# A layer kernel on eight cores: gate work by chunk, a folded second norm, and fewer ScalarE drains

## The edit

There are three parts. The scan, the sigmoid of h and the two multiplies are done for each chunk inside the loop of the gate products, and the first W_out product waits for the chunks one by one. The second layernorm and the first rmsnorm are folded into one scale and bias: the mean square of y is computed as VE * exp(-ln(VE + eps1)) from the variance VE, and `tmstage` is written straight from x, while y is written later, after the evictions of q. And the drains between the ScalarE instructions of most loops are taken out; one drain at the end of a loop stays in most of them.

```diff
@@ gate products, per chunk mc (f_sv, f_bv, then new code) @@
                     last_s = s.activation(out=bvxu[...], in_=bkb[:, :], func=AF.Sigmoid, ...)
-                    s.drain()
                     last_s = s.activation(out=ybuf[...], in_=bkv[:, :], func=AF.Tanh, ...)
...
                     tok[("bv", t, mc)] = s_ve.n
+                    v.drain()
+                    v.tensor_tensor_scan(
+                        hv[:, mc * 512:(mc + 1) * 512],
+                        acomb[:, mc * 512:(mc + 1) * 512],
+                        bvxu[:, mc * 512:(mc + 1) * 512],
+                        hcar[:, mc:mc + 1], OP.mult, OP.add)
+                    v.drain()
+                    r = v.tensor_copy(hcar[:, mc:mc + 1],
+                                      hv[:, mc * 512 + 511:mc * 512 + 512])
+                    s_ve.inc(r)
+                    tok[("scanc", t, mc)] = s_ve.n
                 block.vector(f_bv)
+                def f_gsc(s, t=t, mc=mc):
+                    s.wait_ge(s_ve.h, tok[("scanc", t, mc)])
+                    last_s = s.activation(out=bvxu[:, mc * 512:(mc + 1) * 512],
+                                 in_=hv[:, mc * 512:(mc + 1) * 512],
+                                 func=AF.Sigmoid)
+                    s_se.inc(last_s)
+                    tok[("gsigc", t, mc)] = s_se.n
+                block.scalar(f_gsc)
+                def f_gvc(v, t=t, mc=mc):
+                    v.wait_ge(s_se.h, tok[("gsigc", t, mc)])
+                    v.drain()
+                    v.tensor_tensor(acomb[:, mc * 512:(mc + 1) * 512],
+                                    hv[:, mc * 512:(mc + 1) * 512],
+                                    bvxu[:, mc * 512:(mc + 1) * 512], OP.mult)
+                    v.drain()
+                    r = v.tensor_tensor(ln1g[:, mc * 512:(mc + 1) * 512],
+                                        hv[:, mc * 512:(mc + 1) * 512],
+                                        acomb[:, mc * 512:(mc + 1) * 512], OP.mult)
+                    s_ve.inc(r)
+                    tok[("gc", t, mc)] = s_ve.n
+                block.vector(f_gvc)
...
-            def f_scan(v, t=t, hv=hv):    # all 8 chunks; f_gs and f_gv after it go too
...
@@ product with W_out @@
-                        pe.wait_ge(s_ve.h, tok[("g", t)])
-                        pe.wait_ge(s_ve.h, tok[("bv", t, NCH - 1)])
+                        pe.wait_ge(s_se.h, tok[("bvs", t, NCH - 1)])
...
                     for kc in range(NCH):
+                        if mc == 0:
+                            pe.wait_ge(s_ve.h, tok[("gc", t, kc)])
@@ second layernorm @@
+                last_s = s.activation(out=sstat[:, S_T1:S_T1 + 4], in_=sstat[:, S_LA:S_LA + 4],
+                             func=AF.Exp, scale=cpf2[:, C2_N1:C2_N1 + 1])
...
+                r = v.tensor_tensor(sstat[:, S_T1:S_T1 + 4], sstat[:, S_VE:S_VE + 4],
+                                    sstat[:, S_T1:S_T1 + 4], OP.mult)
...
+            def f_r3p(s, t=t):            # R3 = exp(-0.5 * ln(T1 + eps2)), 4 columns
+            def f_r23(v, t=t):            # R23 = R2 * R3, SU2 = -M * R23, 4 columns
+            def f_w(s, t=t, xv=xv):
...
+                    last_s = s.activation(out=tmstage[:, b * 1024:(b + 1) * 1024],
+                                 in_=xv[:, b * 1024:(b + 1) * 1024],
+                                 func=AF.Identity,
+                                 scale=sstat[:, S_R23 + b:S_R23 + b + 1],
+                                 bias=sstat[:, S_SU2 + b:S_SU2 + b + 1])
...
-            block.scalar(f_y)             # y, now after the evictions of q (f_qe) and ahead of zb
-            def f_ys(s, t=t):             # squares of y, their sum, tmstage = y * scale
```

More of the change, by code:

```diff
@@ L114, in build_program @@
     C2_BUP, C2_BD, C2_BG = 0, 16, 17
-    C2_E1, C2_E2, C2_NH, C2_ID, C2_Q8 = 18, 19, 20, 21, 22
+    C2_E1, C2_E2, C2_NH, C2_ID, C2_Q8, C2_N1 = 18, 19, 20, 21, 22, 23
     S_S1, S_S2, S_M, S_VE, S_R1, S_NMR = 0, 4, 8, 12, 16, 20
     S_SY2, S_R2, S_NM2 = 24, 28, 32
+    S_LA, S_T1, S_R23 = 24, 56, 60
     S_SU2, S_R3 = 36, 40
@@ L461, in build_program @@
                 block.scalar(f_al)
-            if t == 0:
-                dump("d_al", acomb[:, :], s_se, tok[("al", 0, NCH - 1)])
             for mc in range(NCH):
@@ L515, in f_bv @@
                     tok[("bv", t, mc)] = s_ve.n
-                block.vector(f_bv)
-            if t == 0:
-                dump("d_bv", bvxu[:, :], s_ve, tok[("bv", 0, NCH - 1)])
-            def f_scan(v, t=t, hv=hv):
[L521 to L564, removed]
@@ L565, in build_program @@
-            block.vector(f_gv)
+                    if t == 0 and mc == 0:
+                        v.wait_ge(s_gp.h, 1)
+                    v.drain()
[7 more added lines that the diff above has]
+                                      hv[:, mc * 512 + 511:mc * 512 + 512])
@@ new lines, in build_program @@
+                block.scalar(f_gsc)
[11 more added lines that the diff above has]
+                    tok[("gc", t, mc)] = s_ve.n
+                    if mc == NCH - 1:
+                        tok[("g", t)] = s_ve.n
@@ L567, in build_program @@
+                block.vector(f_gvc)
+            if t == 0:
+                dump("d_bv", bvxu[:, :], s_ve, tok[("scanc", 0, NCH - 1)])
+                dump("d_h", hslot[:, :], s_ve, tok[("scanc", 0, NCH - 1)])
             for mc in range(NCH):
@@ L696, in f_l2rs @@
                 s.wait_ge(s_ve.h, tok[("ln2ve", t)])
-                s.activation(out=sstat[:, S_R2:S_R2 + 4], in_=sstat[:, S_VE:S_VE + 4],
+                s.activation(out=sstat[:, S_LA:S_LA + 4], in_=sstat[:, S_VE:S_VE + 4],
                              func=AF.Ln, bias=cpf2[:, C2_E1:C2_E1 + 1])
                 s.drain()
-                last_s = s.activation(out=sstat[:, S_R2:S_R2 + 4], in_=sstat[:, S_R2:S_R2 + 4],
+                s.activation(out=sstat[:, S_R2:S_R2 + 4], in_=sstat[:, S_LA:S_LA + 4],
                              func=AF.Exp, scale=cpf2[:, C2_NH:C2_NH + 1])
+                last_s = s.activation(out=sstat[:, S_T1:S_T1 + 4],
+                             in_=sstat[:, S_LA:S_LA + 4],
+                             func=AF.Exp, scale=cpf2[:, C2_N1:C2_N1 + 1])
                 s_se.inc(last_s)
@@ L707, in f_nm2 @@
                 v.wait_ge(s_se.h, tok[("ln2r", t)])
-                if True:
-                    v.drain()
-                r = v.scalar_tensor_tensor(
+                v.drain()
+                v.scalar_tensor_tensor(
                     sstat[:, S_NM2:S_NM2 + 4], sstat[:, S_M:S_M + 4], -1.0,
                     sstat[:, S_R2:S_R2 + 4], OP.mult, OP.mult)
+                v.drain()
+                r = v.tensor_tensor(sstat[:, S_T1:S_T1 + 4], sstat[:, S_VE:S_VE + 4],
+                                    sstat[:, S_T1:S_T1 + 4], OP.mult)
                 s_ve.inc(r)
@@ L715, in build_program @@
             block.vector(f_nm2)
-            def f_y(s, t=t, xv=xv):
+            def f_r3p(s, t=t):
                 s.wait_ge(s_ve.h, tok[("nm2", t)])
-                s.wait_ge(s_ve.h, tok[("bv", t, NCH - 1)])
+                s.activation(out=sstat[:, S_R3:S_R3 + 4], in_=sstat[:, S_T1:S_T1 + 4],
+                             func=AF.Ln, bias=cpf2[:, C2_E2:C2_E2 + 1])
+                s.drain()
+                last_s = s.activation(out=sstat[:, S_R3:S_R3 + 4],
+                             in_=sstat[:, S_R3:S_R3 + 4],
+                             func=AF.Exp, scale=cpf2[:, C2_NH:C2_NH + 1])
+                s_se.inc(last_s)
+                tok[("r3p", t)] = s_se.n
@@ new lines, in build_program @@
+            block.scalar(f_r3p)
+            def f_r23(v, t=t):
+                v.wait_ge(s_se.h, tok[("r3p", t)])
+                v.drain()
+                v.tensor_tensor(sstat[:, S_R23:S_R23 + 4], sstat[:, S_R2:S_R2 + 4],
+                                sstat[:, S_R3:S_R3 + 4], OP.mult)
+                v.drain()
+                r = v.scalar_tensor_tensor(
+                    sstat[:, S_SU2:S_SU2 + 4], sstat[:, S_M:S_M + 4], -1.0,
+                    sstat[:, S_R23:S_R23 + 4], OP.mult, OP.mult)
+                s_ve.inc(r)
+                tok[("r23", t)] = s_ve.n
@@ L720, in f_y @@
+            block.vector(f_r23)
+            def f_w(s, t=t, xv=xv):
+                s.wait_ge(s_ve.h, tok[("r23", t)])
+                s.wait_ge(s_pe.h, tok[("ln1T", t, NCH - 1)])
+                if t > 0:
+                    osem, oval = tok[("out", t - 1, 1)]
+                    s.wait_ge(osem.h, oval)
                 for b in range(NBLK):
-                    last_s = s.activation(out=ybuf[:, b * 1024:(b + 1) * 1024],
+                    last_s = s.activation(out=tmstage[:, b * 1024:(b + 1) * 1024],
@@ L722, in f_y @@
                                  in_=xv[:, b * 1024:(b + 1) * 1024],
                                  func=AF.Identity,
[L724 to L728, removed]
-            block.scalar(f_y)
-            if t == 0:
-                dump("d_y", ybuf[:, :], s_se, tok[("y", 0)])
@@ L733, in f_ys @@
```

(21 more changed lines are left out.)

## What the kernel has to compute

```python
x = x + attn(layernorm(x))          # seq_preln layer
x = x + ffn(layernorm(x))

def attn(x):                        # a gated recurrence over time
    xp = silu(x @ W_in.T)
    alpha = sigmoid(xp @ W_alpha.T + b_alpha)
    bv = sigmoid(xp @ W_beta.T + b_beta) * tanh(xp @ W_v.T + b_v)
    h_t = alpha_t * h_{t-1} + bv_t  # scan over the 4096 tokens
    return (h * silu(h)) @ W_out.T

def ffn(y):                         # y is the output of the layernorm
    r = rmsnorm(y, gamma1)
    q = r @ Wq + bq                 # 16 heads of 64
    k, v = split((r @ Wdown + bdown) @ Wup + bup)
    u = y + softmax(q k / 8 over the heads of one token) v @ Wo + bo
    h2 = rmsnorm(u, gamma2)
    gate = softmax(h2 @ Wg + bg)    # 8 experts, all of them computed
    return u + sum_e gate_e * (h2 @ We[e])
```

## Baseline

| | value |
|---|---|
| median of 2 runs | 4433.07 us (4430.04 to 4436.1) |
| profiled execution: its time, its span | 4431.05 us, 4429.5 us |
| PE busy | 2521.9 us (57%) |
| DVE busy | 1287.2 us (29%) |
| ACT busy | 1235.5 us (28%) |
| chain that ended last: PE, ACT, DVE, DMA | 44%, 18%, 13%, 13% |
| mean granted TensorE clock, all cores | 0.729 to 0.736 of full speed |

### Its profile

One profiled execution on the slowest core, in us unless ns is written; L12 is line 12 of the kernel. 1 busy time (PEld: TensorE's weight loads), 2 busy tenths in 40 slices (PEclk: granted clock), 3 DMA queues, 4 the chain that ended last, 5 costly groups with the idle time before them and its releaser, 6 DMA issues.

```text
span 4429.5 us, 39494 instructions; the slowest of 8 cores (4404.7 to 4429.5 us)
## 1 busy us (share of the span) xinstructions
PE 2521.9 (57%) x12352; PEld 1184.3 (27%) x12352; DVE 1287.2 (29%) x1752; ACT 1235.5 (28%) x2466; POOL 107.6 (2%) x128
## 2 busy tenths in 40 slices
PE   4535954359553595435954359643685436864368
PEld 1212422124221242212422124211242112321133
DVE  1323213233132331323223332233322233222332
ACT  2442024420244202442034420343202531025310
POOL 0000000000000000000000000000000000000000
PEclk8756977569775697756977569775698757977579
DMA  6411754117431174311734017340183401833025
GB/s 102 76 20 20 120 90 76 20 20 115 94 76 20 20 123 86 76 20 20 133 77 78 18 20 133 76 90 5 20 145 66 94 1 29 151 59 67 1 38 114
DMA packets 136408, 288.52 MB, mean 65 GB/s; under 512 B 4808, under 2 KB 5064, under 8 KB 136208
## 3 DMA queue, kind: packets, MB, share of 16 engines
q0 software_dynamic: 126960, 252.08, 34.2%
q1 hardware_dynamic: 9248, 33.91, 2.1%
HBM read 521.27 MB, written 16.78 MB: 121 GB/s over the span
## 4 chain that ended last, share of the span: by engine, by line
PE 44%; ACT 18%; DVE 13%; DMA 13%; issue 7%; DVEq 3%; ACTq 2%; SPq 0%; POOLq 0%
PE bank L1366 13%; DMA w<-we 8%; ACT hfm L962 5%; PE bank L1073 3%; PE bank L803 3%; PE bank L579 3%; PE bank L480 3%; PE bank L395 3%; DMA w<-w_vT 3%; PE bank L442 3%; PE bank L484 3%; PE bank L1307 3%; ACT vpu L879 2%; DVE sstat L936 2%; ACT kpot L879 2%
## 5 line engine op out<-in xcount | busy, mean ns | idle before, releaser
L1366 PE MATMUL bank<-qpg,w 128*128 128x512 bf16 x4096 | 906.0, 383 | 95.9 <-DMA w<-we 51.7
L1366 PEld LDWEIGHTS bank<-qpg,w 128*128 128x128 bf16 x4096 | 400.6, 99 | 609.9 <-issue 146.7
L1339 DVE TENSOR_TENSOR qpg<-xph,ybuf 128x4096 bf16<-128x4096 bf16 x64 | 283.2, 4426 | 509.5 <-PE bank L1366 508.0
L962 ACT ACTIVATE hfm<-bank,sstat,cpf_s 128x128 bf16<-128x128 f32 x512 | 234.1, 457 | 610.4 <-DVE sstat L941 557.6
L1031 PE MATMUL bank<-hfm 128*64 128x64 bf16 x1024 | 54.5, 242 | 610.1 <-DVE hfm L1016 610.1
L1383 ACT ACTIVATE acomb<-bank 128x512 f32<-128x512 f32 x64 | 38.2, 597 | 1143.9 <-PE bank L1366 1140.0
L579 PE MATMUL bank<-ln1g,w 128*128 128x512 bf16 x512 | 126.1, 412 | 228.0 <-DVE ln1g L562 228.0
L936 DVE TENSOR_REDUCE sstat<-bank 128x4 f32<-128x512 f32 x128 | 88.5, 692 | 445.7 <-PE bank L913 368.4
L1031 PEld LDWEIGHTS bank<-hfm 128*64 128x64 bf16 x1024 | 41.0, 148 | 640.4 <-issue 640.4
L480 PE MATMUL bank<-xph,w 128*128 128x512 bf16 x512 | 133.6, 408 | 130.7 <-DMA w<-w_vT 130.7
L511 DVE TENSOR_TENSOR bvxu<-ybuf,bvxu 128x512 f32<-128x512 f32 x64 | 44.3, 693 | 457.7 <-ACT ybuf L502 457.7
(11 more groups left out here) (134 smaller groups left out, 3216.5 us busy)
## 6 DMA issues: line engine op xcount, KB each, us to landing
w<-we POOLq DMA_DIRECT2D x64, 2048.0 KB, 14.7
w<-w_inT POOLq DMA_DIRECT2D x8, 2048.0 KB, 14.6
w<-w_aT POOLq DMA_DIRECT2D x8, 2048.0 KB, 15.7
w<-w_bT POOLq DMA_DIRECT2D x8, 2048.0 KB, 15.0
w<-w_vT POOLq DMA_DIRECT2D x8, 2048.0 KB, 14.7
w<-w_outT POOLq DMA_DIRECT2D x8, 2048.0 KB, 16.9
w<-wq POOLq DMA_DIRECT2D x8, 2048.0 KB, 27.1
w<-wo POOLq DMA_DIRECT2D x8, 2048.0 KB, 14.9
```

What stands on the lines that cost most here:

```text
L962: last_s = s.activation(out=p1_[bb % 2][:, g4 * 128:(g4 + 1) * 128], in_=bkS[:, g4 * 128:(g4 + 1) * 128], func=AF.Exp, scale=cpf2[:, C2_Q8 ...
L1339: r = v.tensor_tensor(qpg[:, (e % 2) * 4096:(e % 2) * 4096 + 4096] .rearrange("p (c q) -> p c q", q=512), h2v[:, :, :], ybuf[:, e * 512:(e ...
L1366: last_pe = pe.matmul(bk[:, :], wslice(wbuf, kc, mc), qpg[:, (e % 2) * 4096 + kc * 512: (e % 2) * 4096 + (kc + 1) * 512], start=(e == 0 an ...
```

## Timing with the edit

Faster: a run takes 3.9% less time than it did.

The changed kernel takes 0.9611 of the time before (95% interval 0.959 to 0.9632): with 4434.55 us before, 172 us less, about 4262 us. The lowest executions are 4253.4 us after and 4428.85 us before. Some executions take some per cent longer at a lower granted clock on one die, and ratios leave these out while medians (4281.36 us after) do not, so a ratio here is not the quotient of two medians. The forecast was 4250 us.

The account below looks back on a forecast made before the run. The prediction took each of eight tiles, about 553 us, to run one thing at a time where the change acts. Its terms for gate, norm and drains summed to 23 us per tile, 185 in all: 4250 us, range 4185 to 4325.

Parts of the forecast that it names:

- The gate by chunks: Product loop becomes vector-bound, its last product ends some 8 us later, w_outT loads in 16.9 us; only about 2 us gained.
- Attention: Serial loop of 16 blocks, VectorE waiting 2.39 us per block: 0.2 us for each of three drains, 10 us per tile.
- Key/value evictions: Drains taken out of the key and value evictions: 3 us saved per tile.
- the four parts that it gives for a chunk: Vector chain in the product loop: 0.7 multiply, 1.3 scan, 1 sigmoid round trip, 1.45 gate, claimed about 4.8 us.
- The feared fall of the TensorE clock: Strongest opposite case: paced loop lowers the clock, chunks take 7 us, w_outT load starts 19 us later; about 4520 us.
- The folded norm: Second norm: about 9 us go before the transposes, but y (4.3 us) now stands ahead of zb; net 5 us per tile.
- Norms and gate: Drains taken out of the norms and the gate: 3 us saved per tile.
- the price from the norms: Drain cost seen in squares of one chain: undrained 1.04 us each, drained starts 1.22 apart; 0.2 us estimated per attention drain.

## Review

### Why the prediction was right

**The main cause.** The kernel became 3.9% faster (ratio 0.9611, 172 us) mainly because drains between ScalarE instructions went out of serial loops, above all out of attention. All twelve drains taken out of the kernel before, and nothing else, gave 0.9793 (0.970 to 0.9886), 92 us by the point value and 108 us between the lowest executions. The drain after each attention exponential put back into the changed kernel took the ratio to 0.9743, and the attention stage from 108.5 to 116.9 us per tile: 67 us over eight tiles, the largest single part. The gate by chunks alone gave 0.992 and the folded norm alone 0.9946. The three parts add up to 3.4%, which agrees with 3.9% within their intervals; by the lowest executions they are 108, 38 and 23 us, 169 of 175.

**Attention: right, a little too large.** The forecast took 0.2 us for each of three drained gaps in a ring of 16 blocks in which VectorE waits for ScalarE, 10 us per tile. Measured were 0.18 us per gap, from 2.40 and 1.87 us of VectorE wait with and without the drain, and 8.1 us per tile in the changed kernel. The reason that it counts almost in full (three gaps of 0.18 us in 16 blocks are 8.6 us) is that VectorE, TensorE and ScalarE of a block wait for each other in turn: what ScalarE gives up, the block gives up. The Trainium skill, "ScalarE: Activation LUTs", section "What ACT_TABLE_LOAD costs", states that back-to-back ACTIVATEs overlap by about 93 ns. The trace agrees roughly: one write of y takes 1.24 us, four with drains 5.17 us (1.31 apart), and four without 4.63 us (1.13 apart). So a write overlaps the one before by 0.11 us where a drain left a gap of 0.07. The evictions of k and v, next, do not show this overlap.

**Key/value evictions: too large.** The forecast gave 3 us per tile for the one drain between the eviction of k and that of v, in 16 rounds; it was 1.4. The timeline of ScalarE at the start of these evictions, kernel before:

```profile
1885.73 0.68 ACT L879 ACTIVATE kpot<-bank,cph_s 64x512 bf16<-64x512 f32 x1 [0.83 <-PE bank L863]
1886.48 0.69 ACT L879 ACTIVATE vpu<-bank,cph_s 64x512 bf16<-64x512 f32 x1
1887.34 0.68 ACT L879 ACTIVATE kpot<-bank,cph_s 64x512 bf16<-64x512 f32 x1 [0.18 <-issue]
```

And the changed kernel:

```profile
1811.20 0.68 ACT L884 ACTIVATE kpot<-bank,cph_s 64x512 bf16<-64x512 f32 x1
1811.89 0.69 ACT L884 ACTIVATE vpu<-bank,cph_s 64x512 bf16<-64x512 f32 x1
1812.71 0.68 ACT L884 ACTIVATE kpot<-bank,cph_s 64x512 bf16<-64x512 f32 x1
```

The step from k to v falls from 0.75 to 0.69 us only, and one round from 1.61 to 1.51 us, 1.6 us for 16 rounds. Here the two instructions do not overlap even without the drain; sizing this gap like the others was the mis-sized term.

**The gate by chunks: right in kind, half the size.** The forecast said that the loop becomes VectorE-bound at 4.8 us per chunk, that the last product ends later, and that the load of w_outT, the weights of the W_out product, which waits for that last product, leaves only 2 us of the gain. From the fifth on the chunks came 4.72 us apart (one 4.82), the load became the releaser of the W_out product, and the stage shortened by 3.8 us per tile. Two steps of the forecast's arithmetic do not come out: the four parts that it gives for a chunk make 4.45 us and not 4.8, and from 1811 us, its start of the W_out product, to the 1814.22 us of before there are 3 us and not 2. The last product ended about 6 us later (35.8 us after the first one in place of 29.6), not 8, since VectorE does not set the pace from the start: the third and fourth chunk still began 3.45 and 3.78 us after the one before. In the changed kernel the W_out product waits 8.9 us per tile beyond the end of the gate's work. Without that load the kernel took 0.9426 of the time before, against 0.9611 with it, so the load costs some 82 us, which includes whatever the lighter memory traffic is worth. Before, the same load was free: issued at 1786.34 us, it landed some 17 us later, and the gate ended at 1813.98. The feared fall of the TensorE clock in the paced loop did not come. Busy time in the stretch of the loop, kernel before (columns: stretch and its length, busy us and count of PE, PEld, DVE, ACT and POOL, granted clock, DMA share, GB/s):

```profile
1756.00:1786.00 30.00, 29.49 (x128) 12.84 (x128) 4.85 (x7) 9.79 (x15) 0.00 (x0) 0.94 0.00 1
```

And the changed kernel:

```profile
1689.00:1725.00 36.00, 30.28 (x125) 12.52 (x128) 21.18 (x31) 11.96 (x20) 0.00 (x0) 0.94 0.00 1
```

The granted clock is 0.94 of full speed in both: 0.50 to 0.52 in the first microseconds, after a wait for weights, and 1.00, the 2.4 GHz level, for the rest (from 1760 us before, from 1693 us after), although TensorE now waits 1.1 to 1.2 us for VectorE ahead of each of the last four chunks.

**The folded norm: right in kind, a little too large.** About 9 us were to go ahead of the transposes and 4.3 to come back, since y now stands ahead of zb, the output of Wdown that the key/value products read: 5 us net. The changed kernel shows 8.6 us and 3.8 us, and 0.4 us more between the transposes and the Wq product, 4.4 net. The norm alone shows 8.6 and 4.5, and its whole time fell by 24 us, 3 us per tile. ScalarE does this after the last eviction of q (timeline of ScalarE, changed kernel):

```profile
1801.72 1.38 ACT L811 ACTIVATE qpg<-bank,cph_s 64x512 bf16<-64x512 f32 x2 [0.35 <-PE bank L794]
1803.30 4.63 ACT L823 ACTIVATE ybuf<-slotB,sstat 128x1024 f32<-128x1024 f32 x4 [0.19 <-issue]
1807.95 0.68 ACT L853 ACTIVATE zb<-bank,cpf_s 64x512 bf16<-64x512 f32 x1
1809.68 0.68 ACT L884 ACTIVATE kpot<-bank,cph_s 64x512 bf16<-64x512 f32 x1 [1.04 <-PE bank L868]
```

The key/value products need zb, and zb needs ScalarE, which is writing y. y is read only after attention, so this place on the path is one of order, not of need.

**Norms and gate: the size of the saving is seen, its effect is not shown.** The forecast gave 3 us per tile to the drains of the norms and the gate. In the changed kernel each loop of four 1024-column squares or writes in the norms lasts about 0.53 us less (4.80 to 4.27 us for the squares), and the exponentials of the expert gate 0.58 us less: 2.7 us per tile for four such loops and the gate, if all of it were on the path. The stages from the W_in to the W_beta product and from the Wo product to the next tile were 1.1 and 1.8 us shorter. But the first of them holds none of these drains, and the second was 1.9 us longer when all the drains alone were taken out, so these 3 us cannot be credited to the drains.

**How the total came so close.** The forecast was 185 us, and 172 were measured. Per tile the forecast gave 23 us and the stages show 20.7: 3.5 us too much was forecast for key/value and attention and 0.6 us too much for the norm, against 1.8 us too little for the gate, with the 3 us of the norms' drains matched in size alone. The errors offset each other in part, and that part is luck; the mechanisms of attention, the gate and the norm are not.

### What to carry to other kernels

A drain is worth its length times its count where engines wait for each other in turn: here 0.18 us, three times in each of 128 blocks, was worth 67 us. Find such rings by the idle column (here VectorE's 2.39 us per block), and price the gap from a loop of the same kernel that has none, with instructions of the same shape: the price from the norms held for attention and was two times too high for the evictions of k and v. When work moves forward into a product loop, look up which weight load that loop's last product frees: the load may become the next wait, and then most of the gain is not seen (here 2.5 us of 12.7 with the gate alone). Work that nobody needs yet counts if it stands ahead of work on the path in the order of one engine: here the write of y, 4.6 us long, made the stage 3.8 us longer.

### What was not expected of the hardware

- A drain did not cost the same everywhere: 0.18 us between exponentials with a sum and between the 1024-column writes, but 0.06 us between the 512-column evictions of q (two in 1.44 us with, 1.38 without), k and v. Why k and v do not overlap was not tried.
- With only the load of w_outT gone the W_out product started early, chunk by chunk, and the time from there to the second norm's transposes grew by 2.9 us, from 38.0 to 40.9.
- The load of wq took 31.6 us to land in place of 27.1, and 18.9 us without the load of w_outT beside it. Now it also runs beside the load of the next tile's x, which starts at the gate's end (1734.39 us in the fourth tile); that this is what the other 4.5 us are was not tried. It stayed off the path, since wq is read only from 1785.92 us on.
